# Attention maxima one step ahead in place of two, and the second layer's queries packed onto 128 partitions

**Profile.** The page is one execution under the profiler, slowest core; times in us unless marked ns, Lnnn a source line. Parts: engine busy times, 40 slices in busy tenths (PEclk is TensorE's granted clock), DMA queues, the critical chain, the costliest instruction groups (busy, mean ns, idle before and its releaser), DMA issues.

```text
span 1499.3 us, 47422 instructions
## 1 busy us (share of the span) xinstructions
PE 1382.6 (92%) x15599; PEld 893.7 (60%) x15842; DVE 966.2 (64%) x2718; ACT 1008.1 (67%) x1807; POOL 782.9 (52%) x708
## 2 busy tenths in 40 slices
PE   6996999999999999767999899999999999879998
PEld 6642666666666667545455366666666666755554
DVE  6469555555555554888999755555555555575565
ACT  2454888888888885464555788888888888641111
POOL 5001666666666665000999666666666667630000
PEclk9998999999999999889999899999999999989999
DMA  9020000000000003100000100000000000300000
GB/s 292 1 85 0 2 1 0 0 0 0 0 0 0 0 0 119 80 1 12 0 1 1 59 2 0 0 0 0 0 0 0 0 0 1 126 0 1 1 14 15
DMA packets 5857, 30.56 MB, mean 20 GB/s; under 512 B 841, under 2 KB 2889, under 8 KB 3625
## 3 DMA queue, kind: packets, MB, share of 16 engines
q1 hardware_dynamic: 5796, 29.70, 5.7%
HBM read 28.65 MB, written 1.05 MB: 20 GB/s over the span
## 4 chain that ended last, share of the span: by engine, by line
POOL 47%; issue 21%; PE 17%; DVE 10%; ACT 2%; POOLq 1%; DMA 1%; SPq 0%; DVEq 0%; ACTq 0%
POOL r_w L391 38%; POOL r_w L402 4%; PE psum L1039 2%; PE psum L1040 2%; POOL r_w L406 2%; POOL r_ctx L402 2%; PE psum L1038 2%; PE psum L1071 1%; DMA r_w<-in_kcos 1%; POOLq L390 1%; PE psum L1074 1%; PE psum L1073 1%; DVE pr L1148 1%; PE psum L730 1%; POOL r_ctx L406 1%
## 5 line engine op out<-in xcount | busy, mean ns | idle before, releaser
L391 POOL TENSOR_TENSOR r_w<-pr 128x512 bf16<-128x512 f32 x512 | 533.4, 1043 | 293.1 <-ACT pr L535 275.2
L535 ACT ACTIVATE pr<-psum 128x512 f32<-128x512 f32 x768 | 458.1, 597 | 90.9 <-PE psum L872 53.8
L893 PE MATMUL psum<-v,r_w 128*128 (+2 forms) x3328 | 379.5, 192 | 0.0
L889 PE MATMUL psum<-v,pr 128*128 (+1 forms) x3072 | 354.6, 193 | 2.3 <-DVE r_ctx L1201 1.3
L891 PE MATMUL psum<-v,pr 128*128 (+1 forms) x3072 | 350.4, 193 | 0.0
L889 PEld LDWEIGHTS psum<-v,pr 128*128 128x128 bf16 x3072 | 288.5, 97 | 91.7 <-issue 18.7
L872 PE MATMUL psum<-r_q,k 65*128 (+2 forms) x832 | 316.9, 381 | 20.0 <-issue 9.7
L891 PEld LDWEIGHTS psum<-v,pr 128*128 128x128 bf16 x3072 | 283.8, 97 | 76.8 <-issue 0.4
L893 PEld LDWEIGHTS psum<-v,r_w 128*128 128x128 bf16 (+1 forms) x3328 | 307.0, 98 | 0.0
L1171 DVE CUSTOM_DVE_ANT_0 r_w<-psum,r_w 128x401 bf16<-128x401 f32 x512 | 294.3, 577 | 0.0
L524 ACT ACTIVATE r_w<-psum 128x401 bf16<-128x401 f32 x512 | 259.3, 508 | 19.0 <-PE psum L846 11.0
(11 more groups left out here) (250 smaller groups left out, 2349.2 us busy)
## 6 DMA issues: line engine op xcount, KB each, us to landing
r_q<-in_wq SPq DMA_DIRECT2D x2, 2048.0 KB, 21.3
r_q<-in_kcq SPq DMA_DIRECT2D x2, 1536.0 KB, 21.0
r_w<-in_ff SPq DMA_DIRECT2D x3, 1024.0 KB, 8.4
r_q<-in_down SPq DMA_DIRECT2D x2, 1088.0 KB, 10.7
r_w<-in_gate SPq DMA_DIRECT2D x2, 1056.0 KB, 6.1
r_q<-in_up SPq DMA_DIRECT2D x2, 1056.0 KB, 6.7
r_ctx<-in_wo SPq DMA_DIRECT2D x1, 2048.0 KB, 31.6
r_q<-in_wo SPq DMA_DIRECT2D x1, 2048.0 KB, 12.4
```

Of the source, the lines that this page charges most:

```text
L391: nc.gpsimd.tensor_tensor(exp_low[0:rows, slot, :], exp_f[slot][0:rows], exp_high[slot][0:rows], ALU.subtract).then_inc(low_pool[l], 1)
L535: nc.scalar.activation(exp_f[SLOT_OF[t]][0:ROWS[t]], psum[0:ROWS[t], BANK_OF[t], :], ACT.Exp).then_inc(exp_done[l], 1)
L889: pe.matmul(psum[:, 4, at:at + V1], high, vt[:, 0:V1], start=t == 0 and j == 0, stop=False, skip_group_check=True)
L893: last = pe.matmul(psum[:, 4, at:at + V1], low, vt[:, 0:V1], start=False, stop=t == LT - 1, skip_group_check=True)
```

**Timings so far.**

| | us |
|---|---|
| time, median of 3 runs (lowest, highest) | 1512.6 (1502.39, 1514.82) |
| the profiled execution's own time | 1501.58 |
| its span | 1499.3 |
| PE busy | 1382.6 (92%) |
| VectorE (DVE) busy | 966.2 (64%) |
| ScalarE (ACT) busy | 1008.1 (67%) |
| GpSimd (POOL) busy | 782.9 (52%) |
| one reduction of a chunk on VectorE (L1171), mean | 0.577, x512 |

**Reference program.**

```python
q_hk = (hidden_q @ Wq.T).reshape(Bv, Sv, H, K)            # 16 heads, K = 128
q_big = jnp.einsum('bshk,hkq->bshq', q_hk, w_kc_q)        # q = 192
q_big = _apply_rope(q_big, sin_q[None, :, None, :], cos_q[None, :, None, :])
kv_r = _apply_rope(kv_c, sin_k[None], cos_k[None])        # 1601 x 64
q_r = jnp.einsum('bshq,hqr->bhsr', q_big, W_qr)           # r = 64
k_r = jnp.einsum('bld,hdr->bhlr', kv_r, W_kr)
scores = jnp.einsum('bhsr,bhlr->bhsl', q_r, k_r)
attn = jax.nn.softmax(scores, axis=-1)
ctx_c = jnp.einsum('bhsl,bld->bhsd', attn, kv_r)
ctx_lat = jnp.einsum('bhsd,hkd->bhsk', ctx_c, w_kc_kv)
return ctx_lat.transpose(0, 2, 1, 3).reshape(Bv, Sv, H * K) @ Wo.T
```

**Modification.** The maxima are found one step ahead, in the tiles 0, 1, 2, 4 to 8 in place of 0, 1, 3, 4, 6, 7, 9, 10; the negated maxima's row is made in tile 11 of the step before it is used (before: in tile 3 of that step, for a maximum that had been found a step earlier), in bank 7, which the odd products of the sums also use, in place of bank 3. The opening of an attention takes one round of eight chunks in place of two, and the last step alone has no maxima in place of the last two. The differences of the keys move from GpSimd to VectorE; those of batches 1 to 3, with the sums, go into the first step. In the second layer's queries four heads of 96-row halves are laid out as three units of 128 rows each, 24 units in place of 32; two heads share an output of 128 rows, 16 outputs in place of 32, each from a whole unit and a half of another; there are four buffers of rotated queries in place of three, the rotation table has 128 rows of two kinds, and each output of two heads is copied by five ScalarE operations. The preparation of the weights follows that layout (not shown, as are the additions on GpSimd, which only count units in place of heads).

```diff
 MCH = [0, PK - MW]
 MN = JQ * len(MCH)
 LOWEST = -3.0e38
-AHEAD = 2
-MAX_AT = [0, 1, 3, 4, 6, 7, 9, 10]
-NEGATE_AT = 11
-KEY_SUMS_AT = [(0, 1), (0, 4), (1, 1)]
-ROW_AT = 3
-FIRST_ROW = (1, 3)
-ROW_BANK, FIRST_ROW_BANK = 3, 7
+AHEAD = 1
+MAX_AT = [0, 1, 2, 4, 5, 6, 7, 8]
+NEGATE_AT = 9
+KEY_PAIRS_AT = [4, 5, 8, 9, 11, 12]
+ROW_AT = 11
+ROW_BANK = 7
 LAG = 3
 VALUES_AT = {t: [t - LAG] for t in range(LAG + 2, LT)} | {LAG: [], LAG + 1: [0, 1]}
 LOW_DVE = [1, 4, 7, 10]
...
 NG = E + 1
 TH = TOK // 512
 ROUND = 1.5 * 2.0 ** 23
+HG = H // 4
+PT = 3
+UNITS = HG * TH * PT
+PAIR_OUTS = HG * TH * 2
+TABLE_OF = (0, 1, 0)
+A2_COLS = 6 * D
 
 
 def build(nc, x_d, ctx_d, kcos_d, ksin_d, qrot_d, tri_d, sel_d, att_d, ffn0_d, ffn1_d, out_d):
...
         junk0 = xT[:, 1, :]
 
 
-        qrot = pr[0:DH, 0:2, :].rearrange("p a (n s) -> p (a n) s", s=SEQ)
-
-        rot_t = [m.rearrange("p (k t) -> p k t", k=4) for m in (r_w[0:DH, 0:2048], r_w[0:DH, 2048:4096], r_ctx[0:DH, 6144:8192])]
-
-        def rot_parts(n, a):
-
-            return rot_t[n % 3][:, 2 * a + 1, :].bitcast(BF16).rearrange("p (b t) -> p b t", b=2)
-
+        qrot = pr[:, :, :].rearrange("p a q -> p (a q)").rearrange("p (m k s) -> p m k s", m=2, k=4)
+
+        rot_t = [m.rearrange("p (k t) -> p k t", k=4) for m in (
+            r_w[:, 0:2048], r_w[:, 2048:4096], r_w[:, 7168:9216], r_ctx[:, 6144:8192])]
+
+        def rot_parts(u, a):
+
+            return rot_t[u % 4][:, 2 * a + 1, :].bitcast(BF16).rearrange("p (b t) -> p b t", b=2)
+
+        def completes(u):
+
+            return {0: None, 1: 2 * (u // PT), 2: 2 * (u // PT) + 1}[u % PT]
 
         ctxT = [r.bitcast(BF16).rearrange("p (n a e t) -> p n a e t", n=2, a=2, t=P)
                 for r in (r_w[:, 4096:6144], r_q2[:, 0:2048])]
...
             done(nc.gpsimd.partition_all_reduce(wsc[:, 1, 0:3], wsc[:, 0, 0:3], P, bass.bass_isa.ReduceOp.add))
             nc.gpsimd.tensor_scalar(wsc[:, 2, 0:3], wsc[:, 1, 0:3], 1.0 / (C * FF0), 1e-5,
                                     ALU.mult, ALU.max).then_inc(w_sum, 1)
-
-            def key_differences(l):
-                pool.wait_ge(q_mm[l], H * TH)
-                for b in range(BATCH):
-                    one, other = halves(b)
-                    nc.gpsimd.tensor_tensor(k_dif[:, b * PK:b * PK + PK], one, other, ALU.subtract).then_inc(kd_set[l], 1)
 
             def exponentials_low(l):
                 with pool.Fori(0, STEPS) as it:
...
                         act.wait_ge(w_abs, w + 1)
 
             def queries1():
-                for n in range(H * TH + 3):
-                    if n >= 3:
-                        m = n - 3
-                        query_high(1, m)
-                        nc.scalar.activation(query_cols(q2, m // TH, m % TH)[0:D],
-                                             bank(4 + m % 4)[0:D, :].rearrange("p (b s) -> p b s", b=2),
-                                             ACT.Copy).then_inc(q_copy[1], 1)
-                    if n < H * TH:
+                def output(m):
+                    act.wait_ge(q_mm[1], m + 1)
+                    h, th = 4 * (m // 2 // TH) + 2 * (m % 2), m // 2 % TH
+                    even, odd = (bank(4 + m % 4)[n * D:n * D + D, :].rearrange("p (b s) -> p b s", b=2) for n in range(2))
+                    nc.scalar.activation(query_cols(q1, h, th)[0:D], even, ACT.Copy)
+                    nc.scalar.activation(query_cols(q2, h, th)[0:D], even, ACT.Copy).then_inc(q_copy[1], 1)
+                    nc.scalar.activation(query_cols(q1, h + 1, th)[D:P], odd, ACT.Copy)
+                    nc.scalar.activation(query_cols(q1, h + 1, th)[0:D], odd, ACT.Copy)
+                    nc.scalar.activation(query_cols(q2, h + 1, th)[0:D], odd, ACT.Copy).then_inc(q_copy[1], 1)
+
+                for u in range(UNITS + 3):
+                    if u >= 3 and completes(u - 3) is not None:
+                        output(completes(u - 3))
+                    if u < UNITS:
                         for a in range(2):
 
-                            act.wait_ge(q_sum[a], n + 1)
-                            nc.scalar.activation(rot_parts(n, a)[:, 0, :], rot_t[n % 3][:, 2 * a, :],
+                            act.wait_ge(q_sum[a], u + 1)
+                            nc.scalar.activation(rot_parts(u, a)[:, 0, :], rot_t[u % 4][:, 2 * a, :],
                                                  ACT.Copy).then_inc(q_rot_high[a], 1)
 
             def exponentials(l):
-                def max_row(it, at=ROW_BANK):
+                def max_row(it):
                     act.wait_ge(row_ready[l], it + 1)
-                    nc.scalar.activation(q2[D:V1, ds(it * QB, QB)], psum[D:V1, at, :], ACT.Copy).then_inc(row_set[l], 1)
+                    nc.scalar.activation(q2[D:V1, ds(it * QB, QB)], psum[D:V1, ROW_BANK, :], ACT.Copy).then_inc(row_set[l], 1)
 
                 def chunk(it, c, first=False, at=6):
...
                 load_table(ACT.Exp)
                 for n in range(AHEAD):
                     for c in range(MN):
-                        if (n, c) == FIRST_ROW:
-                            max_row(0, at=FIRST_ROW_BANK)
                         chunk(n, c, first=n == 0, at=first_banks(n, c)[0])
+                max_row(0)
                 with act.Fori(0, STEPS - AHEAD) as it:
                     step(it)
-                step(STEPS - 2, more=False)
                 step(STEPS - 1, more=False, last=True)
 
             def turned_ctx(l):
...
                 pe.wait_ge(prep_low[1], len(PREP[1]))
                 pe.wait_ge(ln_xT[2], TT // 2)
                 pe.wait_ge(x_low[1], TT // 2)
-                def rotated(n):
-                    h, out = n // TH, bank(4 + n % 4)
-                    w_high, w_low = ([w[:, h, a, :] for a in range(2)] for w in a_w1)
-                    parts = [rot_parts(n, a) for a in range(2)]
-                    if n >= 4:
-                        pe.wait_ge(q_low[1], n - 3)
-                        pe.wait_ge(q_copy[1], n - 3)
+                def output(m):
+                    q, out = m // 2, bank(4 + m % 4)
+                    if m >= 4:
+                        pe.wait_ge(q_low[1], 2 * (m - 3))
+                        pe.wait_ge(q_copy[1], 2 * (m - 3))
+                    g = q // TH
                     for a in range(2):
-                        pe.wait_ge(q_rot_high[a], n + 1)
-                        pe.matmul(out, w_high[a], parts[a][:, 0, :], start=a == 0, stop=False)
-                        pe.matmul(out, w_low[a], parts[a][:, 0, :], start=False, stop=False)
-                        pe.wait_ge(q_rot_low[a], n + 1)
-                        last = pe.matmul(out, w_high[a], parts[a][:, 1, :], start=False, stop=a == 1)
+                        w_high, w_low = (w[:, 2 * g + a, :] for w in a_w1)
+                        wide, narrow = (PT * q, PT * q + 1) if m % 2 == 0 else (PT * q + 2, PT * q + 1)
+                        for u, at, to, n in ((wide, (m % 2) * 4 * D, 0, P),
+                                             (narrow, 2 * D + (m % 2) * D, (1 - m % 2) * D, D)):
+                            parts = rot_parts(u, a)
+                            first, end = a == 0 and u == wide, a == 1 and u == narrow
+                            pe.wait_ge(q_rot_high[a], u + 1)
+                            pe.matmul(out[to:to + n, :], w_high[:, at:at + n], parts[:, 0, :], start=first, stop=False,
+                                      skip_group_check=True)
+                            pe.matmul(out[to:to + n, :], w_low[:, at:at + n], parts[:, 0, :], start=False, stop=False,
+                                      skip_group_check=True)
+                            pe.wait_ge(q_rot_low[a], u + 1)
+                            last = pe.matmul(out[to:to + n, :], w_high[:, at:at + n], parts[:, 1, :], start=False,
+                                             stop=end, skip_group_check=True)
                     last.then_inc(q_mm[1], 1)
 
-                for n in range(H * TH):
-                    h, th = n // TH, n % TH
-                    if n >= 2:
-                        pe.wait_ge(q_prod, 2 * n - 2)
+                for u in range(UNITS):
+                    q, tile = u // PT, u % PT
+                    g, th = q // TH, q % TH
+                    if u >= 2:
+                        pe.wait_ge(q_prod, 2 * u - 2)
                     for a in range(2):
-                        last = three_products(bank(2 * (n % 2) + a)[0:DH, :],
-                                              [wqc[:, p, :, h, a * DH:a * DH + DH] for p in range(2)], th)
+                        last = three_products(bank(2 * (u % 2) + a),
+                                              [wqc[:, g, p, :, a, tile * P:tile * P + P] for p in range(2)], th)
                     last.then_inc(q_big, 1)
-                    if n >= 2:
-                        rotated(n - 2)
-                rotated(H * TH - 2)
-                rotated(H * TH - 1)
+                    if u >= 2 and completes(u - 2) is not None:
```

(145 more changed lines are left out.)

11 lines of the change are left out of this document (4 added, 7 removed).

**Outcome.** The kernel now needs 2.9% more time.

| | before | after |
|---|---|---|
| time, median us (lowest, highest) | 1513.01 (1502.39, 1515.12) | 1552.72 (1549.38, 1561.47) |
| profiled execution's span, us | 1499.3 | 1547.6 |
| first layer's attention, us | 448.0 | 479.7 |
| second layer's attention, us | 448.5 | 479.5 |
| a step of an attention, mean, us | 13.76 | 14.63 |

The ratio is 1.0286, with a 95% interval of 1.0244 to 1.0327: the changed kernel is slower. The stages are read from TensorE's records: an attention from the first product of the maxima to the last product with the values, a step from one score product to the same one a step later. The two attentions lost 31.7 and 31.0 us, the queries gained 14.1 us, the rest changed by less than 2 us.

The account below looks back on a forecast made before the run. TensorE, VectorE and GpSimd were taken as full together in the queries, TensorE as busy 97.31 of 100 us in attention. Some 13 us from the queries and about 1 us a layer gave 1498 us, 8 in 10 between 1481 and 1517.

Parts of the forecast that it names:

- its account of the attentions: Two attentions, 64 steps of about 13.6 us: the work of a step stays, and a layer gains about 1 us.
- the new place of the maxima's row: Attention steps: the row's 0.59 us copy goes where ScalarE waits 0.2 us for TensorE; nothing counted for its later arrival.
- the strongest way to a slower kernel: Attention: late row and maxima in five tiles running hold TensorE 0.6 us in 62 steps, 37 us, giving 1535 us.
- The openings: Start of each attention: one of two rounds of eight maxima goes, about 5 us, but the row's latency is exposed.
- The queries: Second layer's queries: 480 matmuls for 576, 102 us for 123; after stalls, table and tail, some 13 us gained.
- the ring of engines: Second layer's queries: engines hang on each other with two pairs of banks; about 5 us given back to stalls.

**Why the prediction was wrong.**

The changed kernel took 1552.7 us, 2.9% more than before, where 1498 us and a gain had been forecast.

**The main cause is the turn of the accumulator in every attention step.** VectorE must finish a step's outputs (reciprocal, then product) before TensorE may start the next step's products with the values in tile 4, over the same bank. That takes 1.50 us at least from the last product of the old step: 0.20 us to the reciprocal, 1.03 us for the two operations with 0.43 us between them, 0.26 us back to TensorE. Before, TensorE had 1.97 us between the two: two chunks of maxima, two scores and the row, with what these wait. The change took a chunk and the row out of tile 3 and left 1.21 us, and it put a chunk's reduction on VectorE ahead of the outputs. TensorE then waited 0.57 us in each step, and the interval from tile 4 to tile 5 grew from 1.16 to 2.22 us, 0.34 of it the chunk that moved there and 0.72 this wait with what follows on it. Put ahead of that reduction, with nothing else changed, the outputs gave back 0.29 us a step; with the chunk moved back into tile 3 the wait was gone and the step fell from 14.63 to 14.19 us. That undid half of the loss; the other 0.43 us go with the row's late place and with the turn from one step to the next, below.

**The step of the prediction that failed** is its account of the attentions: that the work of a step stays, and with it, unsaid, the step's time, and that nothing need be counted for the new place of the maxima's row. The work did stay. But the prediction added up work on TensorE and ScalarE and never asked what covered VectorE's outputs. A step grew from 13.76 to 14.63 us, 0.87 us; 62 of them are 54 us. By intervals: tile 4 shorter by 0.41 (the row gone, and a wait with it), tile 5 longer by 1.06 (0.34 chunk, 0.72 wait), tiles 6 to 11 shorter by 0.34 (the chunk), tile 12 longer by 0.42 (the row), the step's turn by 0.14.

**The late row,** with maxima in five tiles running, was named as the strongest way to a slower kernel, at 0.6 us a step and 1535 us. The five tiles running cost nothing of their own: tiles 6 to 11 became shorter by just the chunk that left them. The late row is real, but its price depends on what stands beside it. In the old place its products stood in a wait that TensorE had anyhow, between two chunks, and cost 0.17 us; in tile 11 they cost 0.42 us. Moved alone in the kernel before it made a step 0.50 us longer, 0.23 us of it at the step's turn. With the maxima in their new tiles the chunk in tile 3 is gone and that wait with it: with the row still in tile 3 a step took 14.55 us, with the whole change 14.63, only 0.08 us more (the whole change also finds the maxima one step ahead in place of two). Asked for one tile earlier the row cost the same there, and the step gained only 0.06 us. So the 0.87 us cannot be split between the row and the tiles of the maxima.

**The turn of the step.** The parts alone do not add up (0.50 for the row and 0.79 for the tiles of the maxima, 0.87 together), most of all from tile 12 to the next step's tile 0: 1.31 us before, 1.54 with the row alone, 1.79 with the tiles alone, 1.45 with both. The trace suggests why. With the tiles alone GpSimd's part of tile 9 ended 0.07 us before tile 12's second score product, where 0.61 us had been left before and 0.49 are left in the changed kernel, whose row gives GpSimd time in tile 11. TensorE's register instructions for the next products, which are not counted as busy, stand behind the wait for that part; in one such turn they ran for 0.63 us ahead of the next chunk and for another 0.4 us ahead of the next score. This is read from the traces and no run varied it alone, so this part of the cause is argued and not shown.

**The openings.** The prediction let an attention gain about 1 us at its two ends. From the first round of maxima to the first score the time fell from 12.6 to 8.6 us, where about 5 us had been put down as the gain, and the last step but one grew by 2.8 us, where 2.7 had been put down. What the sum left out is the key pairs in the first step: six operations on VectorE, beside GpSimd's subtractions of the same step. While GpSimd was idle such an operation took 0.58 us; begun well inside a GpSimd subtraction it took 1.12 to 1.41, and three of GpSimd's took 4.23 us together instead of 1.04 each. TensorE then stood for 3.12 us, waiting for the last pair. The first two step intervals of the second layer grew by 7.8 us, 6 more than two ordinary steps did. The Trainium skill, page "SBUF — State Buffer", section "Who interferes with whom", states that a VectorE instruction with two SBUF inputs contends with a GpSimd instruction that reads SBUF; the trace agrees, with 0.58 against 1.41 us for the same instruction.

**The queries** were priced rightly in the gain: 13 us forecast, 14.1 us in the trace. Packed alone, with the old attention, the kernel took 1501.0 us against 1509.8 us, a ratio of 0.9953 (0.9922 to 0.9985). The gain lies in counts: 480 matmuls in place of 576, at 87 instead of 94 in 20 us; the products on VectorE took 1219 ns on 128 partitions and 1215 on 96. That the sum allowed for the lower rate is luck: about 5 us had been given back to stalls in the ring of engines, but TensorE waited there for about 1 us in 100. It lost some 5 us at 56 changes between products with 128 and with 64 weight columns, at 0.09 us each. The stage itself ran 9 to 10 us longer than the sum had it on either side (132.8 for 123, 118.7 for 110), which the difference hides.

**Sum.** Two attentions lost 31.7 and 31.0 us, the queries gained 14.1, the rest came to some 0.3 us in favour: 48 us in the profiled spans, 1499.3 to 1547.6 (39.7 us in the medians).

**What to carry to other kernels.**

Before moving work off a tile, ask what it covered: an instruction can stand in a wait that exists anyway and be nearly free, and cost its full length a few tiles further. Follow every turn of a shared bank (last write, reader's operations, first new write) as a chain of its own, and compare its length with the work that the producer has in between; busy shares show neither. What two moves cost one by one need not add up. When the profile names a releaser, see in the timeline whether the instruction that was needed had long been done.

**What was not expected of the hardware.**

A VectorE operation that reads the result of the one ahead of it started 0.43 us after that one ended, by a semaphore on the same engine: the outputs' 1.03 us hold only 0.60 us of work. Packing 96 rows to 128 left the time of these operations alone on three engines: 1219 for 1215 ns on VectorE (the products), 1379 for 1378 on GpSimd, 630 for 630 on ScalarE; VectorE's sums grew, from 794 to 875 ns. And a change between products with 128 and with 64 weight columns set the next product's start 0.31 us behind the last one's in place of 0.22, where the kernel before, with 96 and 128 columns in turn, has 0.21 to 0.23 throughout (one place apart).
